# Signs of two binary weights between the GELUs of the first two tiles, another write order, and transposes issued by SyncE

### What does this kernel compute?

```
xn = layernorm(x)                                  # rows of 1024
h_mean = xn.mean(over the 4096 rows of a sequence) # -> omega (rotation), codebook row
a = rmsnorm(xn + mix * (xn[:, :64] @ G) @ omega_out.T + vq_mix * vq_row)
h = gelu(xn @ (alpha1 * sign(w1)).T + b1)          # alpha1: mean |w1| of each of 4096 rows
f = h @ (alpha2 * sign(w2)).T + b2                 # alpha2: mean |w2| of each of 1024 rows
out = x + a + f
```

### What was edited?

LAG is 14. ScalarE signs five pieces ahead up to that step, then 7 pieces in 5 steps, so that the second weight's pieces are signed between the GELUs as well. The first weight is read in order and written with a step of 128 bytes, where it was read with a step of 32 bytes and written in order. Tile 0's first o2 pass fills five banks; a second pass fills the sixth, with the sums for alpha2 in its midst. SyncE issues all transposes (turn), and tiles 0 and 1 have four row buffers. VectorE sums weights 4 to 7 before the statistics of groups 4 to 7; groups 8 to 11 move from the second weight's stage to tile 1's o2. The pieces of the projection for the first sequence's omega (ttr) and the steps that hang on them come later by some units.

```diff
-LAG = 12
+LAG = 14
...
-PREP_O = {1: 12, 3: 32, 4: 43, 5: 54}
-PREP_H = {2: (20, 32), 4: (40, 43), 5: (51, 54), 6: (62, 64)}
+PREP_O = {1: (8, 16), 2: (28, 32), 3: (32, 40), 4: (43, 51), 5: (54, 62)}
+PREP_H = {2: (16, 28), 4: (40, 43), 5: (51, 54), 6: (62, 64)}
+
+
...
+ALPHA_AT = {0: 0, 4: 1, 8: 2, 12: 3, 16: 4, 19: 5, 22: 6, 25: 7}
...
+def signs_by(i):
+
+    if i < LAG:
+        return i + 5
+    return min(64, LAG + 5 + (7 * (i - LAG)) // 5)
+
+
 def o2_bank(o):
     if o < 6:
-        return (3, 4, 5, 6, 7, 1)[o]
+        return (3, 4, 5, 6, 7, 2)[o]
     return 3 + o % 2
 
 
...
+    xnb_x = over(g1, "xnb_x", [128, 2 * D], BF16, 24576)
...
+    def rowbuf(t, j):
+        if t < 2 and j >= 2:
+            return xnb_x[:, D * (j - 2): D * (j - 1)]
+        return xnb[:, D * (j % 2): D * (j % 2 + 1)]
+
...
+        issued = {"x": 8}
+
+        def prep_upto(last):
+            for g in range(issued["x"], min(last + 1, NGRP)):
+                prep_load(g)
+            issued["x"] = max(issued["x"], last + 1)
+
...
+        def turn(t, j):
+
+            sy.wait_ge(act_xnb, 4 * t + j + 1)
+            if t >= 2:
+                sy.wait_ge(pe_h1, 32 * t)
+            sy.dma_start_transpose(out=xn_of(t)[:].rearrange("p (c q) -> p c q", c=8)[:, :, 128 * j: 128 * (j + 1)],
+                                   in_=rowbuf(t, j)).then_inc(ld_tr[j], 16)
 
...
+        for j in range(4):
+            turn(0, j)
         for g in range(4, 8):
             prep_load(g)
         for i in range(4, 64):
             w_load(i)
-            if i == 40:
-                for g in range(8, 11):
-                    prep_load(g)
-            if i == 44:
-                prep_load(11)
+            if 17 <= i < 21:
+                turn(1, i - 17)
+            if i == 50:
+                prep_upto(10)
         xb_load(2, 0)
         xb_load(2, 1)
-        prep_load(12)
-        prep_load(13)
...
             for u in range(8):
-                if t in PREP_O:
-                    prep_load(PREP_O[t] + u + 2)
-                if t in (2, 6) and u >= 2:
-                    for i in range(4 + 3 * (u - 2), 7 + 3 * (u - 2)):
-                        op_load(t // 4, i)
+                if t in PREP_O and u < PREP_O[t][1] - PREP_O[t][0]:
+                    prep_upto(PREP_O[t][0] + u + (3 if t == 1 else 2))
+                if t >= 2 and t < NTILE - 1 and u == 0:
+                    turn(t + 1, 2)
+                    turn(t + 1, 3)
+                if t == 1 and u == 5:
+                    turn(2, 0)
+                    xb_load(2, 2)
+                if t == 1 and u == 6:
+                    turn(2, 1)
+                    xb_load(2, 3)
...
+            if t == 1:
+                turn(2, 2)
+                turn(2, 3)
...
-            if i % 4 == 1 and i < 32:
-                q = i // 4
+            if i in ALPHA_AT:
+                q = ALPHA_AT[i]
                 t_.wait_ge(dve_red, 4 * q + 4)
                 if q >= 2:
                     t_.wait_ge(dve_al, q - 1)
...
         t_.wait_ge(dve_al, 8)
         for k in range(32):
             t_.wait_ge(act_sgn, 33 + k)
-            for o in range(6):
+            for o in range(5):
                 j, hf = o // 2, o % 2
-                if k == 0 and o == 5:
-                    t_.wait_ge(act_gelu, 62)
                 mm = t_.matmul(KB[o2_bank(o)][:, :], g0[:, 512 * k + 128 * j: 512 * k + 128 * (j + 1)],
                                s2T[:, D * k + 512 * hf: D * k + 512 * (hf + 1)],
                                start=(k == 0), stop=(k == 31))
                 if k == 31:
                     mm.then_inc(pe_o2, 1)
-        t_.wait_ge(dve_red, 64)
+
         t_.wait_ge(act_gelu, 64)
-        t_.matmul(KB[2][:, :], ones128[:, :], wreg[:, 2048:2560], start=True, stop=True)
-        t_.matmul(KB[0][:, :], ones128[:, :], wreg[:, 2560:3072], start=True, stop=True).then_inc(pe_a2, 1)
+        for k in range(32):
+            if k == 16:
+                t_.wait_ge(dve_red, 64)
+                t_.matmul(KB[0][:, :], ones128[:, :], wreg[:, 2048:2560], start=True, stop=True)
+                t_.matmul(KB[1][:, :], ones128[:, :], wreg[:, 2560:3072], start=True, stop=True).then_inc(pe_a2, 1)
+            mm = t_.matmul(KB[2][:, :], g0[:, 512 * k + 256: 512 * k + 384],
+                           s2T[:, D * k + 512: D * k + 1024], start=(k == 0), stop=(k == 31))
+        mm.then_inc(pe_o2, 1)
         o2_unit(0, 6)
         o2_unit(0, 7)
         for u in range(8):
...
         for i in range(4):
             red(i)
+        accum(0)
         diag(0)
-        accum(0)
         accum(1)
+        for i in range(4, 8):
+            red(i)
+        diag(1)
         stats(4)
         for g in range(5, 8):
             stats(g)
             shift(g - 1)
         shift(7)
-        for i in range(4, 8):
-            red(i)
-        diag(1)
-        accum(2)
-        accum(3)
         for i in range(8, 12):
             red(i)
         diag(2)
+        accum(2)
+        accum(3)
+        for i in range(12, 16):
+            red(i)
+        diag(3)
         for g in range(4, 8):
             accum(g)
         done["acc"] = 8
-        for i in range(12, 32):
+        for i in range(16, 32):
             red(i)
             if i % 4 == 3:
                 diag(i // 4)
         v.drain()
         for kp in range(16):
             w2abs(kp)
-            if 4 <= kp < 8:
-                prep(4 + kp)
-            if kp == 8:
-                accum_to(11)
         v.wait_ge(pe_a2, 1)
-        v.tensor_scalar(alpha2[:, 0:512], KB[2][:, :], 1.0 / H, None, ALU.mult)
-        v.tensor_scalar(alpha2[:, 512:1024], KB[0][:, :], 1.0 / H, None, ALU.mult)
+        v.tensor_scalar(alpha2[:, 0:512], KB[0][:, :], 1.0 / H, None, ALU.mult)
+        v.tensor_scalar(alpha2[:, 512:1024], KB[1][:, :], 1.0 / H, None, ALU.mult)
         v.drain()
...
-                src = src.rearrange("p (h c) -> p c h", c=8)
-                dst = dst.rearrange("p (c h) -> p c h", c=8)
+                src = src.rearrange("p (h c) -> p h c", c=8)
+                dst = dst.rearrange("p (c h) -> p h c", c=8)
...
-        def features(t, j):
+        def rows(t, j):
 
             n = 4 * t + j
             if t < 2:
...
                 src = xbr[:, D * (j % 2): D * (j % 2 + 1)]
                 s.wait_ge(ld_xb[j % 2], 16 * (2 * (t - 2) + j // 2 + 1))
             s.wait_ge(dve_nmr, n + 1)
-            if n >= 2:
+            if t == 1 or n in (8, 9):
+                s.wait_ge(ld_tr[j], 16 * t)
+            if n >= 10:
                 s.wait_ge(ld_tr[(n - 2) % 4], 16 * ((n - 2) // 4 + 1))
-            b = xnb[:, D * (j % 2): D * (j % 2 + 1)]
-            s.activation(b, src, AF.Identity, bias=stt[:, nmc(n): nmc(n) + 1],
+            s.activation(rowbuf(t, j), src, AF.Identity, bias=stt[:, nmc(n): nmc(n) + 1],
                          scale=stt[:, rc(n): rc(n) + 1]).then_inc(act_xnb, 1)
-            if t >= 2:
-                s.wait_ge(pe_h1, 32 * t)
-            s.wait_ge(act_xnb, n + 1)
-            s.dma_start_transpose(out=xn_of(t)[:].rearrange("p (c q) -> p c q", c=8)[:, :, 128 * j: 128 * (j + 1)],
-                                  in_=b).then_inc(ld_tr[j], 16)
 
...
         for j in range(4):
-            features(0, j)
-        for i in range(4):
-            sgn(i)
+            rows(0, j)
         for i in range(32 + LAG):
-            sgn(i + 4)
+            for w in range(signs_by(i - 1) if i else 0, signs_by(i)):
+                sgn(w)
             if i < 32:
                 gelu(0, i)
             if i == 2:
                 head(0)
-            if LAG - 6 <= i < LAG - 2:
-                features(1, i - LAG + 6)
+            if 9 <= i < 13:
+                rows(1, i - 9)
             if i >= LAG:
                 gelu(1, i - LAG)
             if i == LAG + 1:
                 head(1)
-        for i in range(36 + LAG, 64):
-            sgn(i)
+        for w in range(signs_by(31 + LAG), 64):
+            sgn(w)
         for j in range(4):
-            features(2, j)
+            rows(2, j)
```

More of the change, by code:

```diff
@@ L24 @@
 NDEF = 4
-LAG = 12
+LAG = 14
 NOP = 35
-PREP_O = {1: 12, 3: 32, 4: 43, 5: 54}
-PREP_H = {2: (20, 32), 4: (40, 43), 5: (51, 54), 6: (62, 64)}
+PREP_O = {1: (8, 16), 2: (28, 32), 3: (32, 40), 4: (43, 51), 5: (54, 62)}
+PREP_H = {2: (16, 28), 4: (40, 43), 5: (51, 54), 6: (62, 64)}
+MEAN_AT = {2: 5, 6: 1}
+TTR_O = {(2, 6): (0, 3), (2, 7): (3, 6), (3, 0): (30, 33),
+         (6, 2): (0, 3), (6, 3): (3, 6), (6, 4): (6, 9), (6, 5): (9, 12), (6, 6): (12, 15), (6, 7): (15, 18)}
+TTR_H = {3: (6, 30), 7: (18, 33)}
+CHAIN_AT = {3: 1, 7: 0}
+ALPHA_AT = {0: 0, 4: 1, 8: 2, 12: 3, 16: 4, 19: 5, 22: 6, 25: 7}
 XN_AT = {0: 0, 5: 1, 14: 2, 21: 3}
@@ L333, in sync_prog @@
                 for g in range(*PREP_H[t]):
-                    if g + 2 < NGRP:
-                        prep_load(g + 2)
+                    prep_upto(g + 3 if t == 2 else g + 2)
             if t >= NDEF:
@@ L344, in sync_prog @@
                     op_load(t // 4, i)
```

(60 more changed lines are left out.)

### Where does the old version spend its time?

The page is one execution under the profiler, slowest core; times in us unless marked ns, Lnnn a source line. Parts: engine busy times, 40 slices in busy tenths (PEclk is TensorE's granted clock), DMA queues, the critical chain, the costliest instruction groups (busy, mean ns, idle before and its releaser), DMA issues.

```text
span 1946.6 us, 24311 instructions; the slowest of 8 cores (1931.9 to 1946.6 us)
## 1 busy us (share of the span) xinstructions
PE 1849.7 (95%) x8416; PEld 829.3 (43%) x8416; DVE 841.9 (43%) x1179; ACT 717.1 (37%) x850; POOL 205.7 (11%) x355
## 2 busy tenths in 40 slices
PE   2598789999999999999999999999999999999998
PEld 1233334444444444444444444444444444444443
DVE  4524744735244646456622314444444444223141
ACT  4677320413315052341503425253443525234240
POOL 1000102400120312200100000101101010000000
PEclk9799889999999999999999999999999999999999
DMA  7545493667341524438421231525426161313101
GB/s 196 154 130 162 162 221 118 187 157 201 88 154 38 166 98 130 141 75 236 104 89 44 65 119 34 141 65 131 107 56 178 38 142 33 109 44 65 65 1 43
DMA packets 123216, 218.42 MB, mean 112 GB/s; under 512 B 74181, under 2 KB 74278, under 8 KB 123098
## 3 DMA queue, kind: packets, MB, share of 16 engines
q1 hardware_dynamic: 43418, 156.87, 26.3%
q0 software_dynamic: 12096, 43.22, 7.8%
q10 hardware_dynamic: 67584, 16.79, 6.1%
HBM read 158.12 MB, written 41.94 MB: 103 GB/s over the span
## 4 chain that ended last, share of the span: by engine, by line
PE 90%; DMA 3%; DVE 3%; issue 1%; ACT 1%; DVEq 1%; ACTq 0%; POOL 0%; SPq 0%; POOLq 0%
PE K L481 44%; PE K L497 44%; DMA wreg<-w2t 2%; DVE wreg L688 2%; PE K L512 1%; PE K L513 1%; DMA xn_a<-xnb 1%; ACT xnb L976 0%; ACT g L961 0%; ACTq L981 0%; DMA wreg<-w1t 0%; DVE st L627 0%; DVEq L629 0%; PE K L577 0%; DVEq L646 0%
## 5 line engine op out<-in xcount | busy, mean ns | idle before, releaser
L481 PE MATMUL K<-xn_a,s1T 128*128 128x512 bf16 x3840 | 850.7, 381 | 44.0 <-ACT s1T L950 33.5
L497 PE MATMUL K<-s2T,g 128*128 128x512 fp8e4 x3904 | 853.7, 380 | 2.4 <-DVE wreg L704 2.4
L961 ACT ACTIVATE g<-K,b1c_s,alpha 128x512 bf16<-128x512 f32 x512 | 396.2, 777 | 665.1 <-PE K L481 643.3
L481 PEld LDWEIGHTS K<-xn_a,s1T 128*128 128x128 fp8e4 x3840 | 376.8, 98 | 506.4 <-issue 59.8
L497 PEld LDWEIGHTS K<-s2T,g 128*128 128x128 bf16 x3904 | 382.3, 98 | 467.4 <-issue 12.1
L704 DVE SCALAR_TENSOR_TENSOR tmp<-K,alpha 128x512 f32<-128x512 f32 x96 | 66.3, 690 | 315.7 <-PE K L497 315.7
L718 DVE TENSOR_TENSOR preb<-preb,K 128x512 f32<-128x512 f32 x64 | 43.9, 685 | 303.4 <-PE K L513 303.4
L729 DVE SCALAR_TENSOR_TENSOR preb<-preb,rstd,gamma_rep 128x1024 f32<-128x1024 f32 x64 | 82.0, 1281 | 156.4 <-POOL rstd L380 156.4
L1002 ACT ACTIVATE preb<-zbuf,stt 128x1024 f32<-128x1024 f32 x48 | 59.2, 1234 | 126.4 <-DMA zbuf<-x 125.2
L976 ACT ACTIVATE xnb<-xbr,stt 128x1024 bf16<-128x1024 f32 x56 | 69.4, 1239 | 91.6 <-DMA xn_a<-xnb 67.0
L371 POOL TENSOR_TENSOR ve<-mv,konst 128x1 f32<-128x1 f32 x64 | 60.1, 939 | 337.6 <-DVE mv L632 337.6
(11 more groups left out here) (139 smaller groups left out, 695.8 us busy)
## 6 DMA issues: line engine op xcount, KB each, us to landing
pring<-x SPq DMA_DIRECT2D x75, 512.0 KB, 4.1
xbr<-x SPq DMA_DIRECT2D x56, 512.0 KB, 4.9
out<-zbuf POOLq DMA_DIRECT2D x55, 512.0 KB, 3.0
zbuf<-x SPq DMA_DIRECT2D x52, 512.0 KB, 4.4
wreg<-opwz SPq DMA_DIRECT2D x64, 384.0 KB, 5.0
wreg<-w1t SPq DMA_DIRECT2D x32, 512.0 KB, 4.3
wreg<-w2t SPq DMA_DIRECT2D x32, 512.0 KB, 4.8
out<-pring POOLq DMA_DIRECT2D x16, 512.0 KB, 5.7
```

The costliest lines, as they stand in the source:

```text
L481: mm = t_.matmul(bank[:, :], s1T[:, D * m + 128 * c: D * m + 128 * (c + 1)], src[:, 512 * c: 512 * (c + 1)], start=(c == 0), stop=(c == 7))
L497: mm = t_.matmul(bank[:, :], gsrc[:, 512 * k + 128 * j: 512 * k + 128 * (j + 1)], s2T[:, D * k + 512 * hf: D * k + 512 * (hf + 1)], start= ...
L961: s.activation(g_of(t)[:, 512 * m: 512 * (m + 1)], KB[q % 3][:, :], AF.Gelu, bias=b1c[:, m: m + 1], scale=alpha1[:, m: m + 1]).then_inc(ac ...
```

### How long did it take before?

| | us |
|---|---|
| median of 3 runs | 1948.26 (1946.65 to 1948.94) |
| the profiled execution | 1948.18 |
| its span on the slowest core | 1946.6 |
| TensorE matmuls, busy | 1849.7 (95%) |
| VectorE, ScalarE, GpSimd, busy | 841.9, 717.1, 205.7 |
| TensorE busy, 0 to 48.7 us | 13.02 |
| TensorE busy, 60 to 100 us | 25.97 (88 matmuls) |
| TensorE busy, 100 to 150 us | 43.72 (190 matmuls) |
| TensorE busy, 200 to 250 us | 37.26 (165 matmuls) |
| TensorE busy, 250 to 300 us | 43.61 (174 matmuls) |

### What happened to the run time?

Slower: a run takes 2.1% more time than it did.

The kernel became slower. It took 1990.49 and 1991.72 us, and against runs of the kernel before on the same chip the ratio is 1.0212 (95% interval 1.0174 to 1.0251). Three more runs, which lift the median of all five to 2026.08 us, are left out of the ratio, because one die ran at a lower clock than the other in them.

The account below looks back on a forecast made before the run. ScalarE's signs and the loads were to bound the first two tiles, TensorE the rest: 70 us, 117 to 187, 110 and 1 to 298, 10 idle to 308, 30 earlier than before; 1918 us expected, between 1907 and 1932.

Parts of the forecast that it names:

- fourteen steps of tile 0: Start of the first two tiles: fourteen steps end near 70 us, held by loads and VectorE.
- the other 45 signs: Signs after tile 0's fourteen steps: paced by loads at 2.6 us each, 117 us, to 187 us.
- the bound: Signs of the first weight: 128-byte writes might cost as much as strided reads, losing some 10 us of the gain.
- end of both first products: First two tiles: reached at 187 us, after 117 us of signs at the pace of the loads.
- first matmul: Kernel start: near 27 us in place of 33.5, as rows have four buffers and no transpose waits for an earlier one.
- end of both second products: First two tiles: sixteen units of 6.87 us with weights already signed, 110 us, and 1 us for means, to 298 us.
- idle before tile 2: TensorE idles some 10 us: eviction, statistics and accumulation about 5 us, then two transposes 4 to 5 us.
- tile 2 begins: Start of tile 2: near 308 us, 30 us earlier than in the kernel before.
- What was given back: Before tile 2: its last two transposes stand on SyncE behind group 18's load, idling TensorE some 10 us.
- The strongest way to the other side: Four weight buffers, held by sign and pair sum, deliver a weight per 3.5 us: 45 signs take 158 us, total about 1959.
- After tile 2 begins: From tile 2 on: TensorE sets the pace as before.

### Why was the prediction wrong?

**The main cause.** The change is slower because a ScalarE sign that writes single bytes 128 apart takes 4.8 us, where the sign that read with a step of 32 bytes took 2.05 us. The 32 signs of the first weight occupy ScalarE for 151.0 us instead of 65.2, 85.8 us more. ScalarE is then busy without a gap from 50 to 150 us, and TensorE, which needs its GELUs, waits 73.2 us for them in the first products of the first two tiles, where it waited 28.4 us. With only the old sign order put back, the rest of the change made the kernel 0.9% faster than before (ratio 0.9908, 1929.6 us); with only the new write order put into the kernel before, that became 3.1% slower (ratio 1.0308, 2006.3 us). Either way the write order costs a factor of 1.031, about 60 us of those 85.8; the rest of the change gains some 16 to 18 us; together they are the 2.1% measured.

**The step that failed.** The prediction let fourteen steps of tile 0, with 19 signs, end near 70 us, held by loads and VectorE, and took the other 45 signs to be paced by the loads at 2.6 us each. As the only other price of the 128-byte writes it named that of the strided reads, 2.05 us, which would lose some 10 us. That bound was the error. It carried the price of a read over to a write, and no row of the profile before held a strided write. The measured price is 2.3 times the bound. At 4.8 us a sign ScalarE never waited for a load of the first weight, and the DMA share was 0.40 in the stretch where it was busy without a gap. The fourteen steps ended at 111.4 us, 41 us late, and from there to the end of both first products 144 us passed instead of 117. A term with no row of its own should have had a far wider range; instead only 4 chances in 100 were left for slower.

**The term for the bound itself was also mis-sized, the other way.** Signs of 2.05 us instead of 1.05 us were to cost 10 us. With the sign at 1.05 us (its reordering left out) the profiled execution took 1926.2 us, and with it at 2.06 us 1928.7 us: 2.4 us, which is not clear of the noise. What the shorter sign saves, ScalarE spends waiting: 24.4 us in place of 14.0 for loads of the first weight, 25.0 us in place of 9.2 for matmuls before its GELUs.

**The rest of the sum, term by term.** All in microseconds from the start:

| | forecast | the change | strided reads put back | order left out |
|---|---|---|---|---|
| one sign of the first weight | held to 2.6 by loads | 4.83 | 2.06 | 1.05 |
| first matmul | 27 | 22.5 | 23.0 | 23.9 |
| 14 steps of tile 0 end (its 14th GELU) | 70 | 111.4 | 80.8 | 75.9 |
| end of both first products | 187 | 255.3 | 192.8 | 190.1 |
| end of both second products | 298 | 367.6 | 305.0 | 302.4 |
| idle before tile 2 | 10 | 10.4 | 12.0 | 11.4 |
| tile 2 begins | 308 | 378.0 | 317.0 | 313.7 |
| the profiled execution | 1918 | 1990.5 | 1928.7 | 1926.2 |

(The end of the second products in the last two columns is tile 2's start less the idle time.) With the reordering left out, and with it the sign's price, the chain of the forecast holds to within 6 us at tile 2, and those 6 us are there after fourteen steps. From there to the end of both first products 114 us passed, and 112 us with the strided reads put back, where 117 were forecast: the pace of 2.6 us a sign was right once no sign was longer than that.

**What was given back.** The forecast was that SyncE keeps the last two transposes of tile 2 behind the load of group 18, which waits until VectorE has evicted tile 1's last unit and accumulated group 15, and that TensorE is idle for 10 us. It measured 10.4 to 12.0 us in the three kernels with the rebuilt order. In the kernel with the change that chain is the one that ends last, but by less than a microsecond. In the other two it is not: there the load of tile 2's last rows ends last, 5.89 and 6.69 us long and itself issued behind the load of group 17 and a transpose. So the size was right in all three, and in two of them by luck. The kernel before has its tile 2 begin right behind the last unit, so a good part of what the rebuilt order saves is lost again in SyncE's queue. Putting only the last two transposes ahead of the load of group 18 would have won little, at most 0.8 us in the kernel with the change (an estimate from the times of issue); the load of tile 2's last rows would have to move as well. Neither was tried.

**The strongest way to the other side** was named as the ring of weight buffers, with 3.5 us a piece. It was not the cause: with the strided reads put back ScalarE waited only 14.0 us for all loads of the first weight, and from the end of fourteen steps to the end of both first products 112 us passed, not the 158 us of that way.

**After tile 2 begins** the kernel with the change took 1611.0 us and the kernel before 1606.3 us. That TensorE sets the pace there as before is right to some 5 us. In the first 22 us of tile 2, behind the idle stretch, TensorE did 92 matmuls at a granted clock of 0.90, where it did 104 at 1.00; at 0.215 us a matmul (233 in 50 us) that is 2.6 us. Another 1.7 us are waits for VectorE's evictions in later tiles, which the kernel before does not have.

### What carries over to other kernels?

A step that has to be in a copy somewhere can cost differently on its two ends: for ScalarE here, reading floats 32 bytes apart made a 1.05 us sign take 2.05 us, and writing single bytes 16 or more apart made it 4.5 to 4.8 us. If the profile has no row with the new access pattern, measure one instruction with it before weaving it into a schedule, and give such a term a range of its own. When a transposing DMA moves to a queue that also issues loads, look for each wait that now stands ahead of it, and ahead of the load whose rows it turns.

### What did the runs show of the hardware that was not expected?

In a kernel whose signs were written with eight steps in turn, ScalarE's time for 1024 fp8 writes followed how often the writes went to another 16-byte stretch: 1.04, 1.05, 1.33, 2.49, 4.76, 4.51, 4.70 and 4.75 us at steps of 1, 2, 4, 8, 16, 32, 64 and 128 bytes, always reading floats in order. Four writes in a row into one stretch are not enough to make them free, eight are.

The GELU right behind such a sign is longer as well: 0.92 us behind a sign with a step of 128, 0.76 us behind one with a step of 1, both in the same kernel. It starts before the sign's record ends (at 88.72 us, while the sign runs from 84.47 for 4.75 us), so the two overlap.

Whether wider elements, written one to a 16-byte stretch, cost the same was not tried.
